# First attention layer of an eight-core hybrid network: the first sequence's query and key splits move into the projections' program, the second sequence's step-size sums move out of it

## The chip, the cores and the metric

The kernel runs on one Trainium2 chip. All 8 cores run the same program, each on 2 of the 16 sequences, and never talk to each other. The metric is the device time in microseconds (us) of the slowest core. The kernel before takes 854.76 us, the median of 3 runs (854.23 to 858.33).

## What is computed

Eight blocks follow each other on a residual stream of 16 sequences of 256 tokens and 128 features, all in float32: a hybrid of attention and a state space scan, a windowed attention with a gated feed-forward part, a causal attention, the windowed one again, a rotary attention, a mixture of experts, a random-feature attention, and the mixture again. Only the first block matters here. Cut to what the change touches:

```
q = rms(heads(xa @ Wq), qn);  k = rms(heads(xa @ Wk), kn);  v = xa @ Wv
q = q * cos + rotate_half(q) * sin        # the same for k
attn = softmax(q @ k.T / sqrt(8)) @ v     # 16 heads of 8 features, not causal
delta = softplus(dr @ Wdt + bdt)          # the step sizes, |.| and max(.,0) apart
u = xn * gate                             # the scan's inputs, weighted by delta
h = exp(delta * A) * h + delta * u * B    # the scan over time, per feature and state
```

## The kernel before

**Programs and barriers.** The kernel is a chain of programs (`nc.Block()`). In each, the five engines have instruction streams of their own that wait on semaphores; at the end of a program all engines meet before any of them starts the next. The first block consists of a gates program, a projections program (`project_with_deltas_stage`), an attention program (`attention_stage`) and a scan program.

**Order written by hand.** Nothing plans the order: each engine does what its stream says, in that order. Work is tiled by 256 tokens, and a tile is one of the core's two sequences (`SEQ` and `TILE` are both 256), so tile 0 is the first sequence.

**The projections program.** For each tile i: TensorE makes q, k and v (`heads`), the means of squares per head (`means`, L2817), and the rotated halves (`turned`, L2823). ScalarE makes squares and roots. VectorE copies v (L2876), scales q and k by root and weight (`nrm`, L2882), and at the end multiplies by the sine and adds (`sin` L2888, `add` L2891). GpSimd multiplies by the cosine (L2914), one instruction for q and one for k in each tile. Within it VectorE also does part of the scan's preparation, the class `Deltas`: for each tile `add_sizes` (L2735, `pos += small`) and `scale_inputs` (L2739, `U *= pos`).

**Splits.** TensorE's exact products go in bf16: a float32 tile x is split into 3 bf16 parts (cast, subtract, cast, subtract, cast), each of 128x256 elements. In the attention program VectorE splits the first sequence's queries (L858, L861) while GpSimd splits the first sequence's keys (L928, L931), then the second sequence's queries and keys. TensorE passes the time with 16 dummy products (`keep_busy`, L131) and then picks the parts of the first sequence into stacks (`pick`, L672: 48 products in 8 groups), which ScalarE (L807) and VectorE (L865) copy out. On these stacks run the looks (L534, row maxima by VectorE at L554), the scores (L714, L723), exponentials (L821) and values (L746). The second sequence's parts go by DMA to DRAM and come back as stacks (SyncE: L975, L980); its first look needs them.

**Beside it.** GpSimd also clears and fills the value slots (`slots_of`), splits the decay rates, and splits delta and u of both tiles (`Deltas.parts`, L2747 to L2755). SyncE sends these parts to DRAM (`send_parts`, L2766 and L2768), fetches the decay rates (L2577) and the scan's first group (L2513 to L2529). The scan program starts behind the attention program's last VectorE instruction (L883).

Of the kernel before, what the change touches and what calls it, by code (L numbers as in the profile page):

```python
# [581 lines left out]
    return pair_of, user_before  # L582


def attention_stage(k, name, q, kk, QS, KS, v, mx, outs, causal, scale, beside=None):


    nc = k.nc
# [3 lines left out]
    order = [(b, c, jj, a) for b in range(BATCH) for jj in range(2) for c, a in own_looks]  # L592
    first_looks, each = len(own_looks), len(own_looks)
    look_behind_values = (1, 3) if causal else range(5)
    split_q, split_k = (Count(k, f"{s}_split", 2 * PARTS - 1) for s in "qk")
    split_later = {s: Count(k, f"{s}_split_later", 2 * PARTS - 1) for s in "qk"}
    placed = {s: Count(k, f"{s}_terms_placed", 16 * PARTS) for s in "qk"}
    fetched = [Count(k, f"terms_fetched_jj{jj}", 32) for jj in range(2)]
# [15 lines left out]
    raised, logs, recips, moved, out = (Once(k, n, [0, 1, 2]) for n in ("raw", "raw_logs", "recips", "moved", "heads_out"))  # L614

    k.arena.used = k.arena_kept
    low = {s: [[k.arena.take_bf16(SEQ) for _ in range(PARTS)] for _ in range(BATCH)] for s in "qk"}
    vm = [k.arena.take(8 * 128).rearrange("p (c j f) -> p c j f", c=2, j=4) for _ in range(2)]
    shift = [k.arena.take_bf16(SEQ) for _ in range(2)]
    raw, recip = ([k.arena.take(BANK) for _ in range(2)] for _ in range(2))  # L620
# [42 lines left out]
    with nc.Block() as block:  # L663
        @block.tensor
        def _(pe):
            def pick(s, n):
                if n == 0:
                    own = split_q if s == "q" else split_k
                    pe.wait_ge(own.sem, own.at(2 * PARTS - 1))
                for h in range(2):  # L670
                    for part in range(PARTS):
                        last = pe.matmul(pick_bank(s, n)[:, h * SEQ:(h + 1) * SEQ], sel[s][:, 2 * n + h, part, :],  # L672
                                         low[s][0][part], start=(part == 0), stop=(part == PARTS - 1))
                last.then_inc(picked.sem, 1)
# [83 lines left out]
                pe.matmul(moved_to[n], k.c["sum_to_head"], recip[min(n, 1)][:, ended(n)], start=True, stop=True)\  # L758
                    .then_inc(moved.sem, 1)

            keep_busy(k, pe, 7, 16)
            for n in range(4):
                for s in "qk":
                    pick(s, n)
# [87 lines left out]
        @block.vector  # L852
        def _(dve):
            def split(x, parts, count):
                for part in range(PARTS):
                    if part:
                        dve.wait_ge(count.sem, count.at(2 * part))
                    dve.tensor_copy(parts[part], x).then_inc(count.sem, 1)  # L858
                    if part < PARTS - 1:
                        dve.wait_ge(count.sem, count.at(2 * part + 1))  # L860
                        dve.tensor_tensor(x, x, parts[part], ALU.subtract).then_inc(count.sem, 1)  # L861

            def keep_keys(n):
                dve.wait_ge(picked.sem, picked.at(("k", n)))
                dve.tensor_copy(two(KS[0], n), pick_bank("k", n)).then_inc(stacked["k"].sem, 1)  # L865

            def reduce(m):
                b, c, jj, a = order[m]
                dve.wait_ge(looked.sem, looked.at(order[m]))
                if b and m % each == 0:  # L870
                    dve.wait_ge(turned.sem, turned.at((0, jj)))
                look_maxima(dve, mx, banks_of(m), (c, jj, a)).then_inc(reduced.sem, 1)

            def heads_raw(n):
                dve.wait_ge(mixed.sem, mixed.at((0, 3) if n == 0 else (1, 2 * n - 1)))
                at = ended(n)
                dve.tensor_copy(raw[min(n, 1)][:, at], heads(1, n - 1) if n else obank).then_inc(raised.sem, 1)

            def heads_out(n):
                dve.wait_ge(moved.sem, moved.at(n))  # L880
                for jj in range(2) if n == 0 else (n - 1,):
                    part = slice(jj * SEQ, (jj + 1) * SEQ)
                    last = dve.tensor_tensor(outs[jj][:, bass.ds(min(n, 1) * SEQ, SEQ)], raw[min(n, 1)][:, part],  # L883
                                             moved_to[n] if n else moved_to[0][:, part], ALU.mult)
                last.then_inc(out.sem, 1)

            def cut_later_keys(b, s, h):
                c = rounds[s][0]
                dve.wait_ge(weighed.sem, weighed.at((b, s, h)))
                own = half(prob[s % 2], h)[:, :, :, c * 128:(c + 1) * 128].rearrange("p g j t -> p (g j) t")  # L890
                kept = k.c["largest_kq"].unsqueeze(1).to_broadcast([128, 4, 128])
                dve.tensor_tensor(own, own, kept, ALU.min).then_inc(cut_dve.sem, 1)

            split(cols(q, 0), low["q"][0], split_q)
            for jj in range(2):
                last = dve.memset(mx[jj], 0.0)
            last.then_inc(cleared.sem, 1)
            keep_keys(0)
            keep_keys(1)
            keep_keys(2)  # L900
            dve.wait_ge(cleared.sem, cleared.at(1))
            reduce(0)
            keep_keys(3)
            behind = 1 if causal else 2
            for m in range(1, len(order) - behind):
                reduce(m)
            heads_raw(0)
            for m in range(len(order) - behind, len(order)):
                reduce(m)
            if causal:  # L910
                cut_later_keys(1, 1, 1)
            heads_raw(1)
            if causal:
                cut_later_keys(1, 2, 1)
            heads_out(0)
            if causal:
                cut_later_keys(1, 3, 1)
            heads_out(1)
            heads_raw(2)
            heads_out(2)  # L920

        @block.gpsimd
        def _(pool):
# [28 lines left out]
                    kept = k.c["kept_kq"].bitcast(U32).unsqueeze(1).to_broadcast([128, 4, 128])  # L952
                    pool.tensor_tensor(own.bitcast(U32), own.bitcast(U32), kept, ALU.mult).then_inc(cut.sem, 1)

            split(cols(kk, 0), low["k"][0], split_k)
            split(cols(q, 1), low["q"][1], split_later["q"])
            split(cols(kk, 1), low["k"][1], split_later["k"])
            slots_of(0)
# [1 line left out]
                beside.parts(pool)  # L960
            slots_of(1)
            if beside is not None:
                for i in range(TILES):
                    beside.deltas.parts(pool, i)
            if causal:
                for b, s in all_rounds:
                    cut_later_keys(b, s)
# [1709 lines left out]
class Deltas:  # L2677
# [64 lines left out]
    def parts(self, pool, i):  # L2742
        u = self.U[:, self.cols(i)]
        for n in range(PARTS):
            if n:
                pool.wait_ge(self.d_rest.sem, self.d_rest.at(2 * i + n))
            pool.tensor_copy(self.d_low[i][n], self.pos[i]).then_inc(self.d_cast.sem, 1)  # L2747
            if n:
                pool.wait_ge(self.u_rest.sem, self.u_rest.at(2 * i + n))
            pool.tensor_copy(self.u_low[i][n], u).then_inc(self.u_cast.sem, 1)  # L2750
            if n < PARTS - 1:
                pool.wait_ge(self.d_cast.sem, self.d_cast.at(3 * i + n + 1))
                pool.tensor_tensor(self.pos[i], self.pos[i], self.d_low[i][n], ALU.subtract).then_inc(self.d_rest.sem, 1)
                pool.wait_ge(self.u_cast.sem, self.u_cast.at(3 * i + n + 1))
                pool.tensor_tensor(u, u, self.u_low[i][n], ALU.subtract).then_inc(self.u_rest.sem, 1)  # L2755
# [16 lines left out]
        sp.wait_ge(self.whole.sem, self.whole.at(32))  # L2772


def project_with_deltas_stage(k, name, src, wq, wk, wv, q, kk, v, deltas, B, C, qn, kn, rope, eps, inner):


    nc = k.nc
# [4 lines left out]
    pool_s = Steps(k, "cosines", ["cos_q", "cos_k"], TILES)  # L2783
    centered, variance = inner
    root = Once(k, "inner_root", ["ln", "exp"])
    zt = k.arena.take(TILE)
    sq, rs, flat, cosd = ({s: k.arena.take(TILE) for s in sides} for _ in range(4))
    bank = {s: k.psum[:, n, 0:TILE] for n, s in enumerate(("q", "k", "v", "mean_q", "mean_k", "rot_q", "rot_k"))}
# [8 lines left out]
    with nc.Block() as block:  # L2797
        @block.tensor
        def _(pe):
# [30 lines left out]
            heads(1)  # L2830
            means(1)
            turned(1)

        @block.scalar
        def _(act):
# [35 lines left out]
        def _(dve):  # L2871
# [13 lines left out]
            def rotated(i, s):  # L2885
# [4 lines left out]
                dve.wait_ge(pool_s.sem, pool_s.at(i, f"cos_{s}"))  # L2890
                dve.tensor_tensor(dst[s][:, tok(i, TILE)], cosd[s], rs[s], ALU.add).then_inc(dve_s.sem, 1)  # L2891

            deltas.raise_steps(dve)
            scaled(0)
            deltas.add_sizes(dve, 0)
            deltas.scale_inputs(dve, 0)
            rotated(0, "q")
            rotated(0, "k")
            scaled(1)
            deltas.add_sizes(dve, 1)  # L2900
            deltas.scale_inputs(dve, 1)
            rotated(1, "q")
            rotated(1, "k")

        @block.gpsimd
        def _(pool):
            pool_s.prime(pool)
            pool.wait_ge(root.sem, root.at("exp"))
            pool.tensor_tensor(centered, centered, variance, ALU.mult)
            for i in range(TILES):  # L2910
                for s in sides:
                    pool.wait_ge(dve_s.sem, dve_s.at(i, f"nrm_{s}"))
                    pool.wait_ge(dve_s.sem, dve_s.before(i, f"add_{s}"))
                    pool.tensor_tensor(two(cosd[s]), two(flat[s]), both(rope[1]), ALU.mult).then_inc(pool_s.sem, 1)  # L2914

        @block.sync
        def _(sp):
# [446 lines left out]
def softmax_attention(k, name, src, wq, wk, wv, causal, second, beside=None, **project):  # L3364
# [3 lines left out]
    QS, KS = ([k.arena.take_bf16(PAIRS * SEQ).rearrange("p (h t) -> p h t", h=PAIRS) for _ in range(BATCH)]  # L3368
              for _ in range(2))
    mx = [k.arena.take(2 * 128).rearrange("p (c f) -> p c f", c=2) for _ in range(2)]  # L3370
    k.arena_kept = k.arena.used
    if beside is None:
        project_stage(k, f"{name}_qkv", src, wq, wk, wv, q, kk, v, **project)
    else:
        project_with_deltas_stage(k, f"{name}_qkv", src, wq, wk, wv, q, kk, v, beside.deltas, *beside.b_c,
                                  inner=(k.Z[:, :], k.V[:, :]), **project)
    attention_stage(k, name, q, kk, QS, KS, v, mx, (k.H, second), causal, HEAD_DIM ** -0.5, beside)


def network(nc, stages, arrays, layouts, out):  # L3380
# [238 lines left out]
```

## Time and profile before

| what | value |
| --- | --- |
| median of 3 runs | 854.76 us (854.23 to 858.33) |
| the profiled execution's own time | 853.27 us |
| its span, core 0, the slowest | 851.4 us (all cores 846.0 to 851.4) |
| TensorE busy | 745.8 us, 88% of the span |
| VectorE, ScalarE, GpSimd busy | 525.2, 505.0, 342.2 us |
| projections program | about 18 to 35.6 us of the span |
| attention program of the first block | 35.9 to 79.9 us |

A profile is read from the span's start. PE is TensorE, PEld its weight loads, DVE VectorE, ACT ScalarE, POOL GpSimd, SP SyncE, which issues the DMAs. Busy shares are means over the whole span; what one edit is worth has to be read where it stands, by which instruction ends last there.

### The profile page before, as it was taken

The page shows a single profiled execution, that of the slowest core. Times are in us where ns is not written, and L with a number is a line of the kernel's source. Part 1 is how long each engine was busy: PE and PEld are TensorE (multiplying, and loading weights), DVE is VectorE, ACT ScalarE, POOL GpSimd, SP SyncE. Part 2 cuts the span into 40 slices and gives each one's busy share as a digit, 9 for nine tenths or more (in the row PEclk, how much of TensorE's full clock was granted, in tenths as well). Part 3 has the DMA queues.
Part 4 walks back from the last instruction along what each step waited for, and adds up shares of the span by engine and source line. Part 5 has one row for each costly group of instructions (what it writes and reads, how often), then busy time and mean ns, then how long its engine had stood idle before and what let it go on. Part 6 is the DMA issues. An engine that isn't in the chain of part 4 may idle for free. (4 is left out here: it accounts for less than half of the span.)

```text
span 851.4 us, 15916 instructions; the slowest of 8 cores (846.0 to 851.4 us)
## 1 busy us (share of the span) xinstructions
PE 745.8 (88%) x6229; PEld 523.9 (62%) x6229; DVE 525.2 (62%) x802; ACT 505.0 (59%) x929; POOL 342.2 (40%) x311
## 2 busy tenths in 40 slices
PE   7788889888888899899888899899888998787997
PEld 5544566666666477467546477467645877446876
DVE  2683999999925845864664855764664424553523
ACT  5446889898736756764365765774355831345821
POOL 4470999999902720650561640660651000000000
PEclk9898799999999999899999999999999999999999
DMA  8042811110032101300301200300810300000300
GB/s 259 23 122 61 272 48 29 30 31 27 8 119 70 32 2 27 74 2 1 99 2 44 57 2 13 87 2 1 268 35 2 101 0 1 1 1 2 100 2 13
DMA packets 35515, 43.94 MB, mean 52 GB/s; under 512 B 6640, under 2 KB 30832, under 8 KB 34672
## 3 DMA queue, kind: packets, MB, share of 16 engines
q1 hardware_dynamic: 35440, 42.91, 17.6%
q8 instruction: 50, 0.82, 0.4%
q14 instruction: 25, 0.20, 0.1%
HBM read 28.41 MB, written 5.01 MB: 39 GB/s over the span
## 5 line engine op out<-in xcount | busy, mean ns | idle before, releaser
L3216 DVE TENSOR_TENSOR_SCAN arena<-banks,arena 128x1024 f32<-128x1024 f32 x64 | 141.2, 2271 | 4.3 <-ACT banks L3130 4.0
L3241 POOL TENSOR_TENSOR arena<-arena 128x1024 f32<-128x1024 f32 x60 | 139.5, 2357 | 10.0 <-ACT arena L3136 9.9
L1900 POOL TENSOR_TENSOR arena<-arena 128x512 f32<-128x512 f32 x32 | 51.7, 1617 | 90.1 <-DMA arena<-arena 90.1
L3130 ACT ACTIVATE banks<-banks 128x1020 f32<-128x1020 f32 x64 | 64.7, 1011 | 14.9 <-PE banks L2989 14.0
L3136 ACT COPY arena<-banks 128x512 f32<-128x512 f32 x120 | 64.9, 595 | 6.7 <-PE banks L3013 4.5
L1269 ACT ACTIVATE arena<-banks,arena 128x256 f32<-128x256 f32 x128 | 55.8, 474 | 21.7 <-PE banks L1228 21.7
L131 PE MATMUL banks<-w_constants_norm 128*128 128x256 bf16 x449 | 62.4, 277 | 5.1 <-PEq L408 2.4
L554 DVE TENSOR_REDUCE arena<-banks 128x4 f32<-128x1024 f32 (+1 forms) x40 | 48.5, 1223 | 21.0 <-PE banks L539 16.2
L1238 PE MATMUL banks<-arena 128*128 128x256 f32 x256 | 61.3, 396 | 0.0
L1228 PE MATMUL banks<-Z,arena 128*128 128x256 f32 x256 | 57.4, 380 | 0.0
L2989 PE MATMUL banks<-arena 128*128 128x255 bf16 x256 | 40.9, 285 | 18.0 <-DVE arena L3216 15.3
L1326 DVE TENSOR_TENSOR arena<-arena 128x256 f32<-128x256 f32 x128 | 43.3, 427 | 21.2 <-DMA arena<-scratch_g 21.2
L131 PEld LDWEIGHTS banks<-w_constants_norm 128*128 128x128 bf16 x449 | 43.6, 99 | 20.2 <-issue 7.9
L1238 PEld LDWEIGHTS banks<-arena 128*128 128x128 f32 x256 | 50.6, 199 | 8.8 <-issue 1.3
L1228 PEld LDWEIGHTS banks<-Z,arena 128*128 128x128 f32 x256 | 48.5, 190 | 6.9 <-issue 0.4
L1911 POOL TENSOR_TENSOR arena<-arena,w_constants 128x512 bf16<-128x512 f32 x32 | 36.6, 1143 | 27.8 <-DVE arena L1821 27.8
L3013 PE MATMUL banks<-arena,w_ssm_scan 96*128 96x256 bf16 x256 | 46.0, 285 | 1.6 <-ACTq L2480 1.1
L821 ACT ACTIVATE arena<-banks 128x1024 f32<-128x1024 f32 (+1 forms) x48 | 39.7, 880 | 8.7 <-PE banks L723 8.6
L2989 PEld LDWEIGHTS banks<-arena 128*128 128x128 bf16 x256 | 20.9, 100 | 35.4 <-DVE arena L3216 31.5
L1828 DVE TENSOR_REDUCE arena<-banks 128x2 f32<-128x256 f32 x64 | 28.4, 485 | 21.2 <-PE banks L1582 21.2
L1807 DVE TENSOR_TENSOR arena<-arena 128x512 f32<-128x512 f32 x32 | 37.1, 1178 | 6.5 <-DMA arena<-arena 4.0
L1821 DVE TENSOR_TENSOR arena<-arena 128x512 f32<-128x512 f32 x32 | 37.0, 1156 | 2.4 <-POOL arena L1906 1.9
(353 smaller groups left out, 1594.1 us busy)
## 6 DMA issues: line engine op xcount, KB each, us to landing
arena<-arena SPq DMA_DIRECT2D x48, 128.0 KB, 2.3
arena<-in_l_ffn SPq DMA_DIRECT2D x1, 4197.0 KB, 16.8
arena<-scratch_g SPq DMA_DIRECT2D x16, 256.0 KB, 6.8
w_l_ffn<-in_l_ffn SPq DMA_DIRECT2D x1, 3864.5 KB, 15.7
arena<-in_term_picks SPq DMA_DIRECT2D x2, 1536.0 KB, 10.5
arena<-arena SPq DMA_DIRECT2D x32, 64.0 KB, 2.0
arena<-scratch_q SPq DMA_DIRECT2D x6, 256.0 KB, 3.5
arena<-scratch_k SPq DMA_DIRECT2D x6, 256.0 KB, 3.8
```

Source lines behind the costliest of these rows:

```text
L131: pe.matmul(k.psum[:, bank, 0:256], means[:, 0:128], means, start=True, stop=True)
L554: return dve.tensor_reduce(to, at, AX_X, ALU.max)
L1228: pe.matmul(hbank[f], w1[:, e, f * 128:(f + 1) * 128], z[:, cols(i, u)], start=True, stop=True)\
L1238: last = pe.matmul(obank[u], w2[:, e, f, :], hid[u, e][:, f, :], start=False, stop=(e == EXPERTS - 1 and f == 3))
L1269: act.activation(hid[u, e][:, f, :], hbank[f], ACT.Relu, bias=b1[:, e, f:f + 1])\
L1900: pool.tensor_tensor(half[b][:, g, :], half[b][:, g, :], sin_w, ALU.mult).then_inc(sides[b].sem, 1)
L2989: last = pe.matmul(decay_bank[n % 2][:, i // 2, i % 2 * SEQ + 1:i % 2 * SEQ + SEQ], prepared.selected[:, (32 * dg + d) * 128:(32 * dg + d) ...
L3013: last = pe.matmul(ring(t, n, half)[:, i * SEQ:i * SEQ + SEQ], pick[0:96, d * 128:d * 128 + 128], US[par][0:96, :], start=True, stop=True)
L3130: act.activation(bank, bank, ACT.Exp).then_inc(decayed.sem, 1)
L3136: act.copy(buffer_of(t, n)[:, half * 512:half * 512 + 512], ring(t, n, half)).then_inc(copied.sem, 1)
L3216: dve.tensor_tensor_scan(own(n), line(decay_bank[n % 2]), own(n), 0.0, ALU.mult, ALU.add)\
L3241: pool.tensor_tensor(four(h[par][:, m * 1024:m * 1024 + 1024]), four(buffer_of(t, n)), Bs[par].unsqueeze(1).to_broadcast([128, 4, SEQ]), A ...
```

## The change

In the projections program of the first layer VectorE splits the first sequence's keys behind the rotation of tile 0, and GpSimd splits its queries behind the cosines of tile 0. VectorE no longer does `add_sizes` and `scale_inputs` of tile 1; GpSimd does both in the attention program, between the `parts` of tile 0 and of tile 1. The attention program drops both splits and the 16 dummy products ahead of the picks, in this layer only; the projections program gets 12 dummy products at the end of TensorE's stream. The buffers of the parts (`low`) are now taken ahead of both programs. The two later attention layers keep their code.

```diff
 attention_stage:
-    split_q, split_k = (Count(k, f"{s}_split", 2 * PARTS - 1) for s in "qk")
+    split_q, split_k = (Count(k, f"{s}_split", 0 if beside else 2 * PARTS - 1) for s in "qk")
...
             def pick(s, n):
-                if n == 0:
+                if n == 0 and beside is None:
                     own = split_q if s == "q" else split_k
                     pe.wait_ge(own.sem, own.at(2 * PARTS - 1))
...
-            keep_busy(k, pe, 7, 16)
+            if beside is None:
+                keep_busy(k, pe, 7, 16)
...
-            split(cols(q, 0), low["q"][0], split_q)
+            if beside is None:
+                split(cols(q, 0), low["q"][0], split_q)
...
-            split(cols(kk, 0), low["k"][0], split_k)
+            if beside is None:
+                split(cols(kk, 0), low["k"][0], split_k)
...
-                for i in range(TILES):
-                    beside.deltas.parts(pool, i)
+                beside.deltas.parts(pool, 0)
+                beside.deltas.add_sizes(pool, 1)
+                beside.deltas.scale_inputs(pool, 1)
+                beside.deltas.parts(pool, 1)
...
 Deltas.parts:
         for n in range(PARTS):
+            pool.wait_ge(self.scaled.sem, self.scaled.at(i + 1))
...
 project_with_deltas_stage:
             turned(1)
+            keep_busy(k, pe, 7, 12)
...
+            def split_keys():
+                x, parts = kk[:, 0:SEQ], low["k"][0]
+                dve.wait_ge(dve_s.sem, dve_s.at(0, "add_k"))
+                for part in range(PARTS):
+                    if part:
+                        dve.wait_ge(split_k.sem, split_k.at(2 * part))
+                    dve.tensor_copy(parts[part], x).then_inc(split_k.sem, 1)
+                    if part < PARTS - 1:
+                        dve.wait_ge(split_k.sem, split_k.at(2 * part + 1))
+                        dve.tensor_tensor(x, x, parts[part], ALU.subtract).then_inc(split_k.sem, 1)
...
             rotated(0, "k")
+            split_keys()
             scaled(1)
-            deltas.add_sizes(dve, 1)
-            deltas.scale_inputs(dve, 1)
...
+            def split_queries():
+                x, parts = q[:, 0:SEQ], low["q"][0]
+                pool.wait_ge(dve_s.sem, dve_s.at(0, "add_q"))
...
                     pool.tensor_tensor(two(cosd[s]), two(flat[s]), both(rope[1]), ALU.mult).then_inc(pool_s.sem, 1)
+                if i == 0:
+                    split_queries()
```

`split_queries` goes on as `split_keys` does, on GpSimd with `split_q`.

## Rows read from the trace of the kernel before

**Rows 1.** Timeline of VectorE, projections program: start, duration, line, idle before.

```profile
28.28 0.42 DVE L2891 TENSOR_TENSOR arena<-arena 128x256 f32<-128x256 f32 x1
...
29.07 0.43 DVE L2891 TENSOR_TENSOR arena<-arena 128x256 f32<-128x256 f32 x1
30.13 0.42 DVE L2876 COPY arena<-banks 128x256 f32<-128x256 f32 x1 [0.63 <-PE banks L2809]
31.52 0.48 DVE L2882 SCALAR_TENSOR_TENSOR arena<-banks,w_l_attn_a,arena 128x256 f32<-128x256 f32 x1 [0.97 <-ACT arena L2852]
...
32.79 0.41 DVE L2735 TENSOR_TENSOR w_l_ffn<-w_l_ffn 128x256 f32<-128x256 f32 x1
33.24 0.74 DVE L2739 TENSOR_TENSOR w_l_ffn<-w_l_ffn 128x256 f32<-128x256 f32 x1
33.91 0.41 DVE L2888 TENSOR_TENSOR arena<-banks,w_constants 128x256 f32<-128x256 f32 x1
...
35.15 0.42 DVE L2891 TENSOR_TENSOR arena<-arena 128x256 f32<-128x256 f32 x1
```

**Rows 2.** Timeline of VectorE and GpSimd, the two splits of the attention program.

```profile
35.90 0.52 DVE L858 CAST arena<-arena 128x256 bf16<-128x256 f32 x1 [0.32 <-PEq L2797]
36.35 0.67 POOL L931 TENSOR_TENSOR arena<-arena 128x256 f32<-128x256 f32 x1
36.45 0.85 DVE L861 TENSOR_TENSOR arena<-arena 128x256 f32<-128x256 f32 x1
37.08 0.47 POOL L928 CAST arena<-arena 128x256 bf16<-128x256 f32 x1
...
38.37 0.88 POOL L928 CAST arena<-arena 128x256 bf16<-128x256 f32 x2
38.62 0.37 DVE L858 CAST arena<-arena 128x256 bf16<-128x256 f32 x1
```

**Rows 3.** Timeline of TensorE, 15 to 44 us.

```profile
15.55 1.25 PE L131 MATMUL banks<-w_constants_norm 128*128 128x256 bf16 x10
...
26.04 2.07 PE L2823 MATMUL banks<-arena,w_constants 128*128 128x256 f32 x4 [1.50 <-DVE arena L2882]
...
29.93 1.03 PE L2817 MATMUL banks<-arena,w_constants 128*128 128x256 f32 x4
...
32.93 0.70 PE L2823 MATMUL banks<-arena,w_constants 128*128 128x256 f32 x2 [0.17 <-DVE arena L2882]
35.90 3.34 PE L131 MATMUL banks<-w_constants_norm 128*128 128x256 bf16 x16 [2.27 <-PEq L2797]
39.05 4.36 PE L672 MATMUL banks<-arena 128*128 128x256 bf16 x36
```

**Rows 4.** Stretches of half a microsecond: TensorE busy, then its granted clock.

```profile
26.00:26.50 0.50, 0.46 (x1) 0.50 0.00 0
...
29.00:29.50 0.50, 0.50 (x3) 0.65 0.00 0
...
36.00:36.50 0.50, 0.50 (x5) 0.67 0.00 0
...
39.50:40.00 0.50, 0.50 (x6) 0.91 0.00 0
```

**Rows 5.** Timeline of all engines, attention program.

```profile
40.17 0.59 ACT L807 CAST arena<-banks 128x512 bf16<-128x512 f32 x1 [3.63 <-PE banks L672]
...
46.35 0.36 SPq L980 DMA_DIRECT2D arena<-scratch_k  x1
...
55.86 0.39 PE L534 MATMUL banks<-arena 64*128 64x256 bf16 x4
...
59.49 0.40 POOL L2750 CAST w_l_ffn<-w_l_ffn 128x256 bf16<-128x256 f32 x1
...
71.56 0.43 SPq L2766 DMA_DIRECT2D scratch_d<-w_l_ffn  x1
...
79.47 0.42 DVE L883 TENSOR_TENSOR V<-arena,banks 128x256 f32<-128x256 f32 x1 [1.87 <-PE banks L758]
```

More of the change, by code:

```diff
@@ L582, in bank_pairs, with attention_stage @@
     return pair_of, user_before
-def attention_stage(k, name, q, kk, QS, KS, v, mx, outs, causal, scale, beside=None):
+def attention_stage(k, name, q, kk, low, QS, KS, v, mx, outs, causal, scale, beside=None):
     nc = k.nc
@@ L616, in attention_stage @@
     k.arena.used = k.arena_kept
-    low = {s: [[k.arena.take_bf16(SEQ) for _ in range(PARTS)] for _ in range(BATCH)] for s in "qk"}
     vm = [k.arena.take(8 * 128).rearrange("p (c j f) -> p c j f", c=2, j=4) for _ in range(2)]
@@ L2772, in wait_sent, with project_with_deltas_stage @@
         sp.wait_ge(self.whole.sem, self.whole.at(32))
-def project_with_deltas_stage(k, name, src, wq, wk, wv, q, kk, v, deltas, B, C, qn, kn, rope, eps, inner):
+def project_with_deltas_stage(k, name, src, wq, wk, wv, q, kk, low, v, deltas, B, C, qn, kn, rope, eps, inner):
     nc = k.nc
@@ L2785, in project_with_deltas_stage @@
     root = Once(k, "inner_root", ["ln", "exp"])
+    split_q, split_k = (Count(k, f"{s}_split", 2 * PARTS - 1) for s in "qk")
     zt = k.arena.take(TILE)
@@ L2907, in _ @@
             pool_s.prime(pool)
+            def split_queries():
+                x, parts = q[:, 0:SEQ], low["q"][0]
+                pool.wait_ge(dve_s.sem, dve_s.at(0, "add_q"))
+                for part in range(PARTS):
+                    if part:
+                        pool.wait_ge(split_q.sem, split_q.at(2 * part))
+                    pool.tensor_copy(parts[part], x).then_inc(split_q.sem, 1)
+                    if part < PARTS - 1:
+                        pool.wait_ge(split_q.sem, split_q.at(2 * part + 1))
+                        pool.tensor_tensor(x, x, parts[part], ALU.subtract).then_inc(split_q.sem, 1)
             pool.wait_ge(root.sem, root.at("exp"))
@@ L3370, in softmax_attention @@
     mx = [k.arena.take(2 * 128).rearrange("p (c f) -> p c f", c=2) for _ in range(2)]
+    low = {s: [[k.arena.take_bf16(SEQ) for _ in range(PARTS)] for _ in range(BATCH)] for s in "qk"}
     k.arena_kept = k.arena.used
@@ L3374, in softmax_attention @@
     else:
-        project_with_deltas_stage(k, f"{name}_qkv", src, wq, wk, wv, q, kk, v, beside.deltas, *beside.b_c,
+        project_with_deltas_stage(k, f"{name}_qkv", src, wq, wk, wv, q, kk, low, v, beside.deltas, *beside.b_c,
                                   inner=(k.Z[:, :], k.V[:, :]), **project)
-    attention_stage(k, name, q, kk, QS, KS, v, mx, (k.H, second), causal, HEAD_DIM ** -0.5, beside)
+    attention_stage(k, name, q, kk, low, QS, KS, v, mx, (k.H, second), causal, HEAD_DIM ** -0.5, beside)
 def network(nc, stages, arrays, layouts, out):
```

## The prediction

> **What bounds the kernel here.** I read the spans first, to see which core sets the time: core 0, which all rows are of. The busy shares say little about this change, as it touches only some 60 us of the span, so I went to the timeline between 18 and 80 us. Two things end last there. In the projections program it is VectorE: its last `add_k` starts at 35.15 and ends at 35.57 [rows 1], after which every engine starts the attention program, VectorE at 35.90 [rows 2] and TensorE at 35.90 [rows 3]. I take this barrier as 0.33 us. In the attention program TensorE's first pick starts at 39.05 [rows 3], right behind VectorE's third cast of the queries, which ends at 38.62 + 0.37 = 38.99 [rows 2]. The dummy products ahead of it are no bound: they only fill 35.90 to 39.24 [rows 3], and their tail of 0.2 us is shown as pipelined into the picks. So between 35.57 and 39.05 the path is barrier plus split, 3.48 us. From the picks on everything hangs together: copies, looks, row maxima, scores, to the end of the program; when the picks start earlier by x, all of that starts earlier by x, as long as nothing else is late.
>
> **The change, part by part.**
>
> *Taken out of the attention program.* VectorE's split of 3.09 us (35.90 to 38.99 [rows 2]), and GpSimd's, whose third cast is the first half of a pair that starts at 38.37 and lasts 0.88 [rows 2]; its own half ends about 38.8. After the change the picks may start a barrier behind the projections program's end. Calling that end B, the gain is x = 39.05 - (B + 0.33) = 38.72 - B. Were B still 35.57, x would be 3.15 us.
>
> *VectorE's split of the keys in the projections program.* It starts behind `add_k` of tile 0, at 29.07 + 0.43 + 0.03 = 29.53 [rows 1]. VectorE is idle there: 0.63 us ahead of the copy of v and 0.97 ahead of the first scaling of tile 1 at 31.52 [rows 1]. Undisturbed the split would be 3 casts of 0.37, 2 subtractions of 0.42 (as `add_k`) and 4 gaps of 0.03: 2.07 us, ending at 31.6. As measured beside GpSimd's split it is 3.09 us, ending at 32.62. The rows show why: the subtraction at 36.45 ends at 37.30, which is 0.28 behind the end of GpSimd's own subtraction (36.35 + 0.67 = 37.02), and GpSimd's cast at 37.08 is stretched to 0.47, while its undisturbed subtraction is 0.67 [rows 2]. The two engines run in turns, at GpSimd's pace. In the new place GpSimd splits the queries from about 28.28 + 0.42 + 0.05 = 28.75 [rows 1] on, for some 2.95 us, to 31.7, so VectorE is in turns with it for its first two rounds and free for the last: I take 32.3 for the end, with 31.6 and 32.6 as ends of its range.
>
> The Trainium skill, page "SBUF — State Buffer", says of the port pair that VectorE and GpSimd share that it is locked for a whole instruction and that the loser is blocked until then, also for a VectorE instruction with two SBUF inputs against a GpSimd one that reads SBUF. By this rule the new place gives up a part of what it hides. The trace agrees, with the 0.85 us subtraction; had it spoken against the rule, the undisturbed 2.07 us would stand in the sum and the gain would be up to 0.7 us larger.
>
> *What comes late behind it.* The copy of v (0.42) and the scaling of q (0.48) of tile 1 wait behind the split: the latter ends at 32.3 + 0.9 = 33.2 instead of 32.00, the scaling of k at 33.7 [rows 1]. On the other side `add_sizes` and `scale_inputs` of tile 1, 0.41 and 0.74, from 32.79 to 33.98, are gone from VectorE; in before they delay the sine product to 33.91 [rows 1]. Who waits for the scalings is TensorE (`turned`) and GpSimd (cosines); GpSimd's queries are done at 31.7 and hold up neither.
>
> *TensorE's clock.* The means end at 29.93 + 1.03 = 30.96 [rows 3]. In before the next product came as soon as q was scaled, just behind 32.00 [rows 1]; now it comes at 33.25, after 2.3 us without work. After an idle time of 1.50 us the products of 26.04 ran at a granted clock of 0.50, the 1.2 GHz level [rows 3, 4], and after one of 2.27 us the dummies of 35.90 fell to it from 36 us on [rows 3, 4]. So I take the low level for `turned`: four instructions in 2.07 us [rows 3], to 35.3. At the 2.4 GHz level the last pair takes 0.70 us and ends at 33.76 + 0.70 = 34.5.
>
> *VectorE's end.* From the sine product to the end it is 35.57 - 33.91 = 1.66 us [rows 1]. With rotated queries ready at 33.25 + 1.1 = 34.35 it ends at 36.0; at the full clock at 33.95 + 1.66 = 35.6, or 35.8 with one more turn behind GpSimd.
>
> *The 12 dummy products.* They stand behind `turned` on TensorE and the barrier waits for them, so here they are on the path, which their 16 predecessors were not. At the low level one takes 3.34 / 16 = 0.209 us, at the full one 1.25 / 10 = 0.125 [rows 3]. All low: 35.2 + 2.5 = 37.7. The clock came back at about 29.3 in one case and 39.55 in the other [rows 4], 3.3 and 3.7 us after TensorE took up work; from 33.25 on that is 36.6 to 36.9, when 7 or 8 of the 12 are done, and the rest take 0.6: B = 37.3. All full: 34.3 + 1.5 = 35.8, level with VectorE.
>
> *Sum.* B = 37.3 gives x = 38.72 - 37.3 = 1.4 us. The first pick group took 40.17 - 39.05 = 1.12 us, as the clock was still low at 39.5 [rows 4, 5]; six products at 0.125 are 0.75, so up to 0.4 us more is to be had when the dummies just ahead have brought the clock back. I take 0.3 of it: 1.7 us. The ends are 0.6 us (split ends at 32.6, all dummies low, picks partly low) and 3.3 us (full clock throughout, 2.9 + 0.4).
>
> *The rest of the edits at nothing.* GpSimd's `add_sizes` and `scale_inputs` are two operations like its subtraction of 0.67, with gaps 1.5 us in all. GpSimd's queue starts the second sequence's split earlier by about x as well, and its last cast of the parts now ends at 59.49 + 0.40 = 59.9 [rows 5]; after the change at about 59.9 - 1.4 + 1.5 = 60. The added waits in `parts` hold up only what is behind them on GpSimd, which is just this chain. SyncE sends the second tile's parts from 71.56 on [rows 5], 11.6 us later: that is the cover, and without it the 1.5 us would be due in full. The sends of tile 0 and the queue of SyncE past them are only moved earlier. The second sequence's stacks: the last fetch is issued at 46.35, and the look that needs them, the ninth, is at 55.86 [rows 5]; both move earlier alike, and the 9 us between hold. Taking the buffers ahead costs no instruction. The scan follows the attention's last VectorE instruction, not a transfer that SyncE's earlier queue would leave behind, so I count on nothing being given back.
>
> **The rivals.**
>
> *The clock is full in the projections.* TensorE keeps the 2.4 GHz level through `turned` and the dummies, so B = 35.8, x = 2.9 and with the picks 3.3 us: 851.5 us. For it: the pair of 32.93 took 0.70 us in before, the full level [rows 3], in spite of 1.1 us of idle time ahead of it. Against it: the idle time doubles, and 1.50 us was once enough. On some cores it may be so, but the slowest counts.
>
> *The clock stays low through the picks.* Slower than before: the 12 dummies are fewer than 16, and they stand in part under a low clock, so that it doesn't come back before the picks. There are 48 picks, all but 12 of them in the row of 36 that took 4.36 us [rows 3]. At 0.209 us instead of 0.125 they cost 48 x 0.084 = 4.0 us more, against 1.0 us gained at B = 37.7: 3.0 us slower, 857.8 us. It decides from about 12 more low picks than before. For it: the clock in before came back only behind 3.7 us of work [rows 4]. Against it: from 33.25 on TensorE is busy almost without a break but for the barrier.
>
> *Nothing comes of it.* The second sequence's transfers, or another queue, now end last and hold the program's end where it was: 854.8 us. Against it are the 9 us and the 11.6 us above.
>
> **How the numbers follow.** The forecast, a gain of 0.6 to 2.7 us, gets 0.62; the full clock 0.18; nothing 0.10; the low picks 0.07; anything else 0.03. The sum is made against the profiled execution, 853.27 us, which becomes 851.6; the runs' median is 1.5 us above it, and I carry the gain over: 854.76 - 1.7 = 853.1 us. The range takes the full clock in (851.5, less a microsecond for the scatter of medians, as the three runs differ by 4.1 us) and ends at 856.5, between nothing and the low picks: 850.4 to 856.5. What a measurement can tell from no change is 0.5%, 4.3 us. All of the cases lie within it, the full clock's 3.3 us nearest, so the chances are 0.05 faster, 0.90 the same, 0.05 slower.
>
> **What would show each step.** VectorE's key split between 29.5 and 32.3, its subtractions at 0.7 to 0.9 us beside GpSimd's; the first scaling of tile 1 at about 32.7; TensorE at 0.50 granted clock from 33.2 on and its 12 dummies as the last thing ahead of the barrier, until about 37.3; the first pick at 37.6 with no wait ahead; the last VectorE instruction of the attention, which ended at 79.47 + 0.42 = 79.9 in before [rows 5], at about 78.2; GpSimd's last cast of the parts near 60 and SyncE's sends of tile 1 still behind it. The prediction is wrong if the projections end at 36 or behind 38.5, if the picks run at half rate for more than a microsecond, or if the attention's end doesn't follow the picks' start.

## The result and the profile after

The changed kernel takes 851.6 us, the median of 20 runs, beside 854.75 us for the kernel before; the ratio is 0.9966, with a 95% interval of 0.995 to 0.9981. That is a gain of 2.9 us (1.6 to 4.3), 0.34%. Forecast were 1.7 us and 853.1 us, in a range of 850.4 to 856.5. The profiled execution took 852.99 us. In some executions of any of these kernels one die, or both, runs at a lower clock and takes some per cent longer; the ratios leave these out, and so need not match the medians of all 20 runs.

The spans and granted clocks of its two longest cores:

```profile
core 1: 845.8 us, clock 0.978
...
core 6: 851.2 us, clock 0.972
```

The other six are at 843.0 to 845.7 us. Core 6 is 5.4 us longer than the next and sets the time by itself. It is the core that the page shows, so the lines below are core 6's where those of before are core 0's. Times of two cores are counted from each core's own start, and they don't run in step, so what can be compared is a distance within one core. I count from VectorE's first `raise_steps`, which no edit touches. It starts at 24.39 us in before:

```profile
24.39 0.88 DVE L2729 TENSOR_SCALAR w_l_ffn<-banks,w_l_attn_a 128x256 f32<-128x256 f32 x2 [6.81 <-ACT w_l_ffn L2716]
```

VectorE after, core 6; the lines answer to [rows 1] and [rows 2]:

```profile
24.49 0.88 DVE L2733 TENSOR_SCALAR w_l_ffn<-banks,w_l_attn_a 128x256 f32<-128x256 f32 x2 [6.82 <-ACT w_l_ffn L2720]
...
29.17 0.42 DVE L2898 TENSOR_TENSOR arena<-arena 128x256 f32<-128x256 f32 x1
29.63 0.64 DVE L2906 CAST arena<-arena 128x256 bf16<-128x256 f32 x1
30.31 0.55 DVE L2909 TENSOR_TENSOR arena<-arena 128x256 f32<-128x256 f32 x1
...
32.16 0.29 DVE L2906 CAST arena<-arena 128x256 bf16<-128x256 f32 x1
32.37 0.41 DVE L2883 COPY arena<-banks 128x256 f32<-128x256 f32 x1
32.71 0.86 DVE L2889 SCALAR_TENSOR_TENSOR arena<-banks,w_l_attn_a,arena 128x256 f32<-128x256 f32 x2
34.49 0.42 DVE L2895 TENSOR_TENSOR arena<-banks,w_constants 128x256 f32<-128x256 f32 x1 [0.92 <-PE banks L2829]
...
35.81 0.42 DVE L2898 TENSOR_TENSOR arena<-arena 128x256 f32<-128x256 f32 x1
```

The key split (L2906, L2909) runs from 29.63 to 32.45, 2.82 us, and the first scaling of tile 1 starts at 32.71, as expected (32.3 for the split's end, "about 32.7"). The last instruction ends at 36.23; 36.0 was expected with TensorE's clock low. GpSimd's first subtraction and second cast of the queries, on the same core:

```profile
29.35 0.78 POOL L2934 TENSOR_TENSOR arena<-arena 128x256 f32<-128x256 f32 x1
30.19 0.40 POOL L2931 CAST arena<-arena 128x256 bf16<-128x256 f32 x1
```

They end at 30.13 and 30.59, VectorE's instructions beside them 0.14 us and 0.27 us later (30.27 and 30.86).

TensorE after, first core 6, then core 2; the lines answer to [rows 3]:

```profile
28.80 1.03 PE L2823 MATMUL banks<-arena,w_constants 128*128 128x256 f32 x4
33.23 2.07 PE L2829 MATMUL banks<-arena,w_constants 128*128 128x256 f32 x4 [3.41 <-DVE arena L2889]
35.10 2.77 PE L131 MATMUL banks<-w_constants_norm 128*128 128x256 bf16 x12
38.17 4.54 PE L671 MATMUL banks<-arena 128*128 128x256 bf16 x36 [0.30 <-PEq L2803]
```

```profile
29.61 1.03 PE L2823 MATMUL banks<-arena,w_constants 128*128 128x256 f32 x4
32.71 1.13 PE L2829 MATMUL banks<-arena,w_constants 128*128 128x256 f32 x4 [2.07 <-DVE arena L2889]
33.68 1.47 PE L131 MATMUL banks<-w_constants_norm 128*128 128x256 bf16 x12
35.45 4.09 PE L671 MATMUL banks<-arena 128*128 128x256 bf16 x36 [0.30 <-PEq L2803]
```

The same code runs in two ways. On core 6 `turned` (L2829) takes 2.07 us and the 12 dummies 2.77; they end the program at 37.87, 1.6 us behind VectorE. On core 2 the two take 1.13 and 1.47. Four cores (0, 4, 5, 6) are like core 6, four (1, 2, 3, 7) like core 2, although all were idle for 1.78 us or more ahead of `turned`. The granted clock shows the difference (the lines answer to [rows 4]), on core 6:

```profile
33.00:33.50 0.50, 0.27 (x1) 0.50 0.04 16
...
39.00:39.50 0.50, 0.50 (x6) 0.87 0.04 11
```

and on core 2, in stretches of a microsecond:

```profile
32.00:33.00 1.00, 0.29 (x1) 1.00 0.03 8
34.00:35.00 1.00, 1.00 (x11) 1.00 0.00 0
```

In the attention program, core 6, the lines that answer to [rows 5]:

```profile
46.98 1.68 SPq L984 DMA_DIRECT2D arena<-scratch_k  x1
...
55.17 0.39 PE L534 MATMUL banks<-arena 64*128 64x256 bf16 x4
...
60.43 0.42 POOL L2755 CAST w_l_ffn<-w_l_ffn 128x256 bf16<-128x256 f32 x1
...
73.94 0.43 SPq L2771 DMA_DIRECT2D scratch_d<-w_l_ffn  x1
...
78.77 0.42 DVE L883 TENSOR_TENSOR V<-arena,banks 128x256 f32<-128x256 f32 x1 [1.87 <-PE banks L757]
```

The parts' last cast ends at 60.85 and SyncE sends tile 1 from 73.94 on, 13 us later, so nothing here waits for the moved sums. The stacks' last fetch, at 46.98, is 8.2 us ahead of its look.

**The distances, in us from the first `raise_steps`, mean of the 8 cores.** Core 6 above, for instance: first pick 38.17 - 24.49 = 13.68. Where a kernel was profiled twice, both stand there.

| kernel | first pick | first pick to attention's end | first scan | ratio of times, interval |
| --- | --- | --- | --- | --- |
| before | 14.41, 14.51 | 41.20, 40.99 | 60.58, 60.67 | 1 |
| changed | 12.52, 13.16 | 40.63, 40.84 | 57.92, 59.04 | 0.9966 (0.995 to 0.9981); again 0.9967 (0.9954 to 0.9979) |
| sums alone | 13.61 | 40.73 | 58.81 | 0.9978 (0.9966 to 0.999) |
| splits alone | 13.45 | 40.77 | 59.02 | 0.9951 (0.9934 to 0.9968) |
| no dummies | 11.88, 12.18 | 42.37, 42.18 | 58.74, 58.83 | 0.9932 (0.9916 to 0.9949); again 0.9964 (0.993 to 0.9998) |
| 24 dummies | 14.65 | 40.58 | 60.04 | 0.9987 (0.9972 to 1.0003) |
| 10 in the gap, 4 behind | 11.54, 11.57 | 40.58, 40.57 | 57.00, 57.04 | 0.9956 (0.9944 to 0.9969); again 0.9962 (0.9939 to 0.9986) |
| queries late | 12.73 | 40.57 | 57.72 | 0.9957 (0.9942 to 0.9972) |

### The profile page after: what moved, and what is told of

The parts are those of the page before. It is cut to its first block and busy times, and to the rows that moved or that the text cites. A ratio compares the mean times of both kernels' runs of the same rounds, so it can differ in the third digit from the quotient of the medians.

```text
span 851.2 us, 15912 instructions; the slowest of 8 cores (843.0 to 851.2 us)
## 1 busy us (share of the span) xinstructions
PE 745.9 (88%) x6225; PEld 524.2 (62%) x6225; DVE 525.4 (62%) x800; ACT 504.8 (59%) x929; POOL 344.0 (40%) x313
## 6 DMA issues: line engine op xcount, KB each, us to landing
arena<-in_l_ffn SPq DMA_DIRECT2D x1, 4197.0 KB, 14.4
```

## The experiments

Two profiles of one kernel show first how far the distances repeat.

> The kernel before, unchanged, for a second profile: how far spans and distances differ between two executions of one kernel. If the distances are set by the program, first raise_steps to first pick is again 14.4 us in the mean of the cores and to the first scan 60.6; the spans may differ by 3 us through TensorE's clock.

Measured: 14.51 to the first pick and 60.67 to the first scan, within 0.1 us of the first profile, while the cores' spans moved by up to 6.4 us (core 2: 846.0 and 852.4). The distances repeat better than the spans, in the mean. Core by core they don't: in both profiles three cores reach the first pick within 13.42 to 13.65 us and five within 14.66 to 15.30, and core 1 went from 15.20 to 13.65. What parts them is TensorE's clock ahead of the change. The five had it low for a part of 24 to 31 us, and their products of tile 1 came later. Before, core 1 (one of the five) and core 2 (one of the three), the same four products:

```profile
29.00 1.89 PE L2805 MATMUL banks<-H,w_l_attn_a 128*128 128x256 f32 x4
```

```profile
27.36 1.03 PE L2805 MATMUL banks<-H,w_l_attn_a 128*128 128x256 f32 x4
```

So a mean distance holds only as far as the mix of such cores does. The verdicts below rest on distances, read core by core where the mix matters, and on times where intervals allow it.

> The changed kernel, unchanged, for a second profile and a second series beside the same runs of before. First raise_steps to first pick 12.5 us and to the first scan 57.9 us again, time 2 to 4 us below before. If the gain behind the first attention that the first profile shows (4.4 us at 360 us of the span, against 2.7 at the first scan) is chance of the clock, it is not there again; if it is the change's doing, it is.

Measured: time 0.9967, the same as the first series. The distances moved more than expected, 13.16 and 59.04, as six of eight cores now had the low clock in `turned` (four in the first profile). The mean of both is 12.84 to the first pick, 1.62 us less than before, and 58.48 to the first scan, 2.15 less. The gain grows behind it again: by some 367 us, counted from the span's start, it was 5.4 us in the first and 3.8 us in the second profile, mean of the cores against the mean of before's two profiles. It shrinks towards the end: the mean spans of the cores differ by 4.6 and 2.0 us (845.5 and 848.1 against 850.1).

**The two halves of the change.** The sums alone:

```diff
 before, attention program, GpSimd:
-    for i in range(TILES): beside.deltas.parts(pool, i)
+    parts(pool, 0); add_sizes(pool, 1); scale_inputs(pool, 1); parts(pool, 1)
 before, projections, VectorE:
-            deltas.add_sizes(dve, 1)
-            deltas.scale_inputs(dve, 1)
```

> The kernel before, with only the second sequence's add_sizes and scale_inputs moved to GpSimd in the attention program. Distance from VectorE's first raise_steps to the first pick, mean of the 8 cores: 14.4 us before, 12.5 after the whole change. Theory of the path: VectorE's sine product no longer waits for 1.15 us of sums, so the program ends about 1.0 us earlier and the picks start at 13.4 us; time 1.0 us below before. Rival (the splits alone make the gain, the sums were hidden): 14.4 us and no change in time. Both: GpSimd's parts end 1.5 us later and nothing waits for them.

Measured: 13.61 us, 0.85 less than before's 14.46, and 0.9978, 1.9 us. Group by group it is the same: cores 2, 3 and 5 need 12.5 to 12.7 us, the others 13.9 to 14.4, each about 0.9 less than their like in before. The sine product starts at 33.98, right behind the scaling at 33.57, where 1.15 us of sums stood before; but the first add is stretched by GpSimd's cosine, 0.62 instead of 0.42. Core 0:

```profile
33.57 0.48 DVE L2885 SCALAR_TENSOR_TENSOR arena<-banks,w_l_attn_a,arena 128x256 f32<-128x256 f32 x1 [0.38 <-ACT arena L2855]
33.98 0.42 DVE L2891 TENSOR_TENSOR arena<-banks,w_constants 128x256 f32<-128x256 f32 x1
34.44 0.62 DVE L2894 TENSOR_TENSOR arena<-arena 128x256 f32<-128x256 f32 x1
```

The splits alone; GpSimd's order in the attention program is that of before again:

```diff
 changed kernel, projections, VectorE:
             scaled(1)
+            deltas.add_sizes(dve, 1)
+            deltas.scale_inputs(dve, 1)
```

> The changed kernel, with the second sequence's sums put back on VectorE behind the scalings of tile 1. Theory of the path: where TensorE's clock is low, the 12 dummy products end last anyway and nothing is lost; where it is full, VectorE ends 1.0 us later than the dummies. Mean distance to the first pick 12.5 + 0.5 = 13.0 us, time 0.5 us above the changed kernel, 2.4 below before. Rival (the two moves are equally needed): 13.5 us or more, and half of the gain gone.

Measured: 13.45 us, 1.0 less than before, so each half by itself is worth about 0.9 us and neither alone is the change. The loss against the changed kernel's 12.84 is 0.6, near the 0.5 expected, but a part of it is the mix: seven of the eight cores had the low clock in `turned`. They need 13.2 to 13.7 us, as such cores of the changed kernel do, so nothing is lost there. The one at the full clock, core 5, needs 12.80 instead of 11.5 to 11.8. On core 0, a low one, the dummies ended at 35.78 + 2.31 = 38.09 and VectorE at 36.86 + 0.43 = 37.29, so its later end is covered.

The time, 0.9951, is lower than the distances allow, but its interval overlaps the changed kernel's.

**Are the dummies on the path?** Twice as many:

```diff
-            keep_busy(k, pe, 7, 12)
+            keep_busy(k, pe, 7, 24)
```

> The changed kernel with 24 dummy products instead of 12 at the end of the projections. Theory that they are on the path: the picks start 12 x 0.109 = 1.3 us later at the full clock, up to 2.5 at the low one, so mean distance 14.0 us and 1.4 us more time. Rival (VectorE or another engine ends the program): no change.

Measured: 14.65 us, 1.8 more than the changed kernel's 12.84, and nothing left of its gain to the first pick; the time is 0.9987. They are on the path. At the full clock (core 2) the distance is 12.80, 1.3 more, as expected; the rest of the 1.8 comes from seven cores with the low clock. On core 0 (first `raise_steps` at 24.87) the 24 end at 39.05 and the picks follow at 39.35:

```profile
35.46 3.59 PE L131 MATMUL banks<-w_constants_norm 128*128 128x256 bf16 x24
```

None at all:

```diff
             turned(1)
-            keep_busy(k, pe, 7, 12)
```

> The changed kernel without the 12 dummy products at the end of the projections. Theory that they are on the path: on the cores with the low clock the picks start 1.1 to 1.6 us earlier, on the others nothing changes; mean distance 11.8 us; the picks (36 in 4.09 us when the clock is full) take 4.1 to 6 us. Theory that they pay for themselves by the clock: the picks and what follows take more than that again, from the first pick to the attention's last VectorE instruction 41.2 us or more instead of 40.6, and the time is that of the changed kernel or above it.

Measured: 11.88 us to the first pick (11.8 expected), but the way from there to the attention's end takes 42.37 us instead of 40.63. On core 0 `turned` ran at the full clock, and without the dummies TensorE was idle for 1.61 us ahead of the picks, which then fell to half rate:

```profile
33.10 1.13 PE L2829 MATMUL banks<-arena,w_constants 128*128 128x256 f32 x4 [2.14 <-DVE arena L2888]
35.84 5.76 PE L671 MATMUL banks<-arena 128*128 128x256 bf16 x36 [1.61 <-PEq L2803]
```

```profile
36.00:37.00 1.00, 1.00 (x8) 0.61 0.00 0
...
39.00:40.00 1.00, 1.00 (x8) 0.69 0.48 131
```

Up to the attention's end the sum is 54.25 us against 53.15 and 54.00 in the changed kernel's two profiles: the dummies cost 0.8 us (12.84 less 12.03) and save 1.5 (42.28 less 40.74), so both theories hold a part, and up to there the second wins. Yet the time came out lowest of all, 0.9932. So I ran it again.

> The changed kernel without dummy products at the end of the projections, a second time, beside the version with dummies in the gap. Its profile gave 58.7 us to the first scan, which is 0.2 above the changed kernel's two profiles (58.5), yet its time was 5.8 us below before, 3 us more than the changed kernel's. If that is chance of TensorE's clock in few runs, it is now 2 to 3.5 us below before. If the missing products shift something behind the attention for good, it is again 5 us or more below, and the gain at 360 us of the span is again 5 us or more.

Measured: 12.18 and 58.83 us, close to the first profile, and a time of 0.9964. Its interval (0.993 to 0.9998) holds both theories. It is wide because two of its nine runs took 857.1 and 859.1 us; the other seven took 848.6 to 851.8, and the median of the nine is 849.4 us beside 855.1 for before. That leans to the second theory, without showing it. The gain at some 367 us of the span was there again, 5.6 us in both profiles, of which some 1.8 us came behind 290 us. TensorE's granted clock shows where from. Core 0, before, changed and without dummies:

```profile
344.00:348.00 4.00, 2.46 (x10) 0.85 0.58 131
348.00:352.00 4.00, 3.40 (x17) 0.50 0.51 118
```

```profile
344.00:348.00 4.00, 4.00 (x22) 0.57 0.30 69
348.00:352.00 4.00, 3.22 (x9) 1.00 0.00 0
```

```profile
344.00:348.00 4.00, 2.67 (x13) 1.00 0.25 59
348.00:352.00 4.00, 4.00 (x27) 1.00 0.00 0
```

In 300 to 375 us of the span a core spent, in the mean, 4.3 and 2.1 us at the low clock in before's two profiles, 3.4 and 3.8 in the changed kernel's, and 0.4 and 0.9 without dummies. Whether the missing products cause that, 300 us later, or whether it is the luck of two profiles, stays open. So does whether the kernel without dummies is the fastest of all.

**Is the idle time the cause of the low clock?**

```diff
             means(1)
+            keep_busy(k, pe, 7, 10)
             turned(1)
-            keep_busy(k, pe, 7, 12)
+            keep_busy(k, pe, 7, 4)
```

> The changed kernel with 10 dummy products ahead of turned(1), in TensorE's idle 2.0 to 3.4 us, and 4 instead of 12 behind it. Theory that the clock falls because of this idle time: the two products of turned take 1.13 us on all cores instead of 2.07 on half of them, VectorE ends the program, mean distance from the first raise_steps to the first pick 11.4 us (12.5 for the changed kernel), the 36 picks in 4.1 us, first raise_steps to first scan about 1 us less than the 57.9 of the changed kernel. Rival (the clock's fall has nothing to do with the gap): half of the cores still at 2.07 us, and a distance of 12 us or more.

Measured: `turned` takes 1.13 us on all eight cores, and they reach the first pick within 11.50 to 11.81 us, where the changed kernel's go from 11.48 to 13.69. First scan at 57.00, the least of all kernels, and a time of 0.9956. Core 5:

```profile
30.26 1.03 PE L2823 MATMUL banks<-arena,w_constants 128*128 128x256 f32 x4
31.13 1.25 PE L131 MATMUL banks<-w_constants_norm 128*128 128x256 bf16 x10
33.24 1.13 PE L2829 MATMUL banks<-arena,w_constants 128*128 128x256 f32 x4 [0.86 <-DVE arena L2890]
34.21 0.60 PE L131 MATMUL banks<-w_constants_norm 128*128 128x256 bf16 x4
35.98 4.09 PE L671 MATMUL banks<-arena 128*128 128x256 bf16 x36 [1.18 <-PEq L2803]
```

That dummies in the gap keep the clock is shown: all eight cores are at the full one here, and all eight in the next run, against six of 16 in the changed kernel's two profiles. That the idle time's length decides is not: on five cores, core 1 for one, 2.32 or 2.33 us of idle time still stood between dummies and `turned`, and it took 1.13 us too. The 4 dummies behind `turned` instead of 12 win nothing here by themselves, as the changed kernel's cores at the full clock are at 11.5 to 11.8 us as well.

> The version with 10 dummies in the gap and 4 behind, a second time, for its place against the two others of this call: distance to the first pick 11.5 us on every core, to the first scan 57.0, time 3.8 us below before and about 1 below the changed kernel.

Measured: again 1.13 us for `turned` on all eight cores, 11.57 and 57.04 us, as expected, and 0.9962 in time, 3.2 us below before. It beats both kernels in every distance; in time its lead over the changed kernel is 0.3 to 0.9 us, which the intervals don't part, and it has none over the kernel without dummies.

**Do VectorE and GpSimd slow each other?**

```diff
 changed kernel, projections, GpSimd:
                     pool.tensor_tensor(two(cosd[s]), ...)
-                if i == 0:
-                    split_queries()
+            split_queries()        # behind both tiles
```

> The changed kernel with GpSimd's split of the queries behind its cosines of tile 1. Theory that VectorE's key split is slowed by taking turns with GpSimd: it takes 2.1 us or less instead of 2.8, and the first scaling of tile 1 starts 0.7 us earlier. GpSimd's split, 2.9 us, now ends last: distance to the first pick 12.8 us and no gain in time. Rival (the operations take that long by themselves): 2.8 us as before, distance 13.4 us.

Measured, core 0:

```profile
29.45 0.29 DVE L2906 CAST arena<-arena 128x256 bf16<-128x256 f32 x1
29.77 0.43 DVE L2909 TENSOR_TENSOR arena<-arena 128x256 f32<-128x256 f32 x1
...
31.02 0.29 DVE L2906 CAST arena<-arena 128x256 bf16<-128x256 f32 x1
31.23 0.42 DVE L2883 COPY arena<-banks 128x256 f32<-128x256 f32 x1
31.57 0.47 DVE L2889 SCALAR_TENSOR_TENSOR arena<-banks,w_l_attn_a,arena 128x256 f32<-128x256 f32 x1
```

The split takes 29.45 to 31.31, 1.86 us instead of 2.82; a cast is 0.29 instead of 0.64, a subtraction 0.43 instead of 0.55. Running beside GpSimd's split costs 0.96 us. The first scaling starts at 31.57, 7.27 us behind the first `raise_steps` (24.30), where it is 8.22 in the changed kernel. GpSimd's split, up to 36.65, ends last: first pick at 12.73 us, as forecast (12.8). In time it gained 3.7 us all the same, 0.9957, which I had not expected: to the first scan it takes 57.72 us, 0.8 less than the changed kernel. The dummies are no longer on its path, and its picks all ran at the full clock (40.57 from pick to end).

**One step further.** VectorE's copy of v for tile 1 was put between the second cast and the second subtraction of the split, in the version with dummies in the gap.

> As the kernel with 10 dummy products in TensorE's idle time and 4 behind, and VectorE's copy of v for tile 1 put between the second cast and the second subtraction of its key split, where it waits for GpSimd anyway. Theory that VectorE ends the program at the full clock: 0.3 us off the first scaling, distance to the first pick 11.2 us instead of 11.5, first scan 56.7 instead of 57.0; the time 0.3 us lower, less than can be told. Rival (the split grows by the copy's 0.4 us): 11.5 us again.

Measured: the copy vanished in the split, which grew only from 2.82 to 2.90 us, but the first scaling started 0.23 us behind it without a recorded wait, 8.27 us from the first `raise_steps` where it was 8.22. Core 0 (first `raise_steps` at 23.66):

```profile
30.07 0.64 DVE L2909 CAST arena<-arena 128x256 bf16<-128x256 f32 x1
...
31.41 0.29 DVE L2909 CAST arena<-arena 128x256 bf16<-128x256 f32 x1
31.93 0.88 DVE L2892 SCALAR_TENSOR_TENSOR arena<-banks,w_l_attn_a,arena 128x256 f32<-128x256 f32 x2 [0.23 <-issue]
```

The distance to the first pick on cores 0 to 3 was 11.64, against 11.51 and 11.65 in the two profiles without this edit: no gain, and the split didn't grow by the copy, so neither theory had it. The time was 0.9954 (0.994 to 0.9968).

## Why the prediction was right, and where a size was off

**The path.** In before barrier plus split stood behind VectorE's last add; now the picks start a barrier behind the program's end: right. On all eight cores the picks start 0.30 us behind the last dummy product, and the distance from the first pick to the attention's end is 40.57 us in every kernel whose picks run at the full clock.

**The key split in its new place.** 2.82 us measured, 2.77 in the sum (29.53 to 32.3). The experiment with late queries shows that GpSimd's split beside it costs 0.96 of it; undisturbed it is 1.86 us, 0.2 less than my 2.07, as the cast is 0.29 and not 0.37. The Trainium skill, page "SBUF — State Buffer", section "Who interferes with whom", says that a VectorE instruction with two SBUF inputs contends with a GpSimd instruction that reads SBUF. The trace agrees for the subtraction, 0.55 us beside GpSimd's cast against 0.43 alone.

**TensorE's clock and the dummies.** The sum took the low level, which four and six of the eight cores had in two profiles; the full one, my first rival, was the rest. On the low cores the dummies ended the program 1.6 us behind VectorE (core 6), as said; on the full ones VectorE's end at 35.13 and the dummies' at 35.15 (core 2) are level, as said as well. My B = 37.3 stands for a distance to the first pick of 37.63 - 24.39 = 13.2. The ten low core profiles had 13.2 to 13.7, 13.6 in the mean, and gained 0.9 us on before's 14.46 where the sum has 1.4. The six full ones had 11.5 to 11.8 and gained 2.9, just the rival's figure. My own sign of being wrong, projections that end at 36, is theirs (35.15 on core 2). The mean of all, 1.62, comes close to 1.4 because the two are mixed, and that is luck.

The low cores' term that was too small is the dummies: 2.1 us in the sum, 2.77 on core 6, 2.2 to 2.8 on all ten. The clock came back there at about 39.1, by its granted share of 0.87 in 39.0 to 39.5, 5.9 us after TensorE took up work and not 3.3 to 3.7, so that all 12 ran low and the first picks too.

The groups of before say more. Cores that had kept the full clock up to 31 us, at 13.4 to 13.7 in before, now have 3.41 us of idle time ahead of `turned`. Seven core profiles are of this kind, and six of them had the low clock and need 13.7 us: these six gain nothing. The gain is made by the others, which needed 14.7 to 15.3 and now need 11.5 to 13.6, for what TensorE lost ahead of 31 us is hidden behind VectorE's key split. The sum was made on core 0, one of these, and the prediction doesn't tell the two kinds apart.

**The picks at a better clock.** 0.3 us in the sum. The way from first pick to attention's end went from 41.10 to 40.74, 0.36 us.

**The rest, which I put at nothing.** Up to the attention's end the gain is 1.98 us, close to the 1.7 forecast; the time fell by 2.9. The first scan is 2.15 us earlier, and in 100 to 300 us of the span a core spent 4.0 and 4.2 us at the low clock in before's profiles but 1.4 and 2.6 in the changed kernel's. I let everything behind the picks start earlier by just x, with nothing added and nothing given back. In these profiles the lead was not constant: 5.4 and 3.8 us at 367 us, 4.6 and 2.0 in the mean spans. What moves the clock's low stretches so far downstream was not shown, and two profiles of each are few. Nor is it shown that the time needs it: the interval of 1.6 to 4.3 us holds the 1.7 of the forecast and the 3.3 of the first rival. The 2.9 us lie outside the 0.6 to 2.7 that the forecast gave its own case, and nearer to the rival.

**GpSimd's and SyncE's queues.** Right in what mattered: the parts end at 60.85 with 13 us of cover. The moved sums took 0.73 and 0.72 us there, 1.6 us with gaps, for 1.5. One row was misread: the stacks' last fetch in before is issued at 47.30 and not at 46.35, so its cover was 8.6 us and not 9; it is 8.2 now.

**The rivals.** The full clock came true on some cores; 851.5 us was its time, and the measured one is 851.6, but that match is luck too, as the slowest core of the profile had the low clock. The low clock through the picks is what the kernel without dummies shows: 36 picks in 5.76 us instead of 4.09. It costs 1.5 us in the mean of the cores and not 4.0, for on core 0 the clock is back at about 39.6 us, before the 36 picks are done, and not only after 48. That nothing comes of it is ruled out by the interval.

## What to carry to other kernels

Work that ends a program on its critical engine can be moved ahead into that engine's idle time, but VectorE's and GpSimd's splits slowed each other there, which cost a third of the key split's length. Put dummy products into an idle gap of TensorE that other work bounds. Ahead of a barrier that waits for them, 12 of them cost 0.8 us and saved 1.5 up to the attention's end, and yet the runs without them were not slower. When eight cores have eight clocks, measure distances within a core, for two executions of one kernel differ in a core's span by more than such a change is worth. But look at each core: a mean over eight can hide two groups, and can match a forecast by their mix.

## What the runs showed of the hardware

Two executions of the unchanged kernel differ by up to 6.4 us in one core's span, and by 0.1 us in the mean distance to the first pick. An idle time of 2.07 us ahead of `turned` left core 2 at the 2.4 GHz level and one of 2.03 us had core 0 at 1.2 GHz, in one execution (2.07 us for its two products against 1.13): the length of the gap alone doesn't tell. On core 6, with 3.41 us of idle time ahead of `turned`, the clock was back only about 5.9 us after TensorE took up work; on core 7, with the same idle time, it never fell. A VectorE cast of 128x256 to bf16 takes 0.29 us alone and 0.64 beside GpSimd's split.
